# A decoder block on eight cores: filler products of TensorE moved, value arrays of 18 instead of 32 columns per head, and a new order of steps

## The edit

- `s_v` and `c_v` go from 32 to 18 columns per head (`PAIR = 2 * VALUES`). The value product loads and writes 18 columns instead of 32. Only columns 9 to 17 are filled with zeros and column 8 with ones; the fillings no longer wait for one another or for the values.
- `s_v`: ScalarE fills 64x9 columns instead of 2048. `c_v`: GpSimd fills 64x9 and 64x1 instead of 2048 and 64x1.
- Fillers: eleven `warm.0` steps instead of ten, the added one just ahead of the first self-attention scores (`s1.0`); the four `warm.1` steps among the last feed-forward steps are gone.
- A new table. GpSimd does the fillings of `c_qslots` (`fill.0.2`), of `s_v`'s and `c_v`'s ones, and `c_v`'s zeros ahead of the first power (`spow.0`). The mean of the weights (`wsum`, `wcross`, `wmean`) stands in the self-attention of item 0 and 1 instead of in the cross-attention. The turn of items 1 to 3 (`zT.1`) stands ahead of `s2.0` and the projections `v.0` and `kp.0` ahead of the unseen-key strips `s1m.0`. In the feed-forward part the steps of items 2 and 3 are interleaved.

```diff
+PAIR = 2 * VALUES            # VALUES = HD + 1 = 9
 VC = 32
 ORDER_TEXT = """
-warm.0 const.0 warm.0.1 fill.0.3 warm.0.2 warm.0.3 sstats.0 warm.0.4 const.0.1 warm.0.5 const.0.2 aconst.0.1
-aconst.0 spow.0 warm.0.6 warm.0.7 sbase.0 z.0 zT.0 xn.0 hmask.0 s2m.0.1 warm.0.8 sbase.0.1 aconst.0.2 kp.0 sstats.1
-s2m.0 s1m.0 qp.0 warm.0.9 km.0 v.0 qc.0 qm.0 vtake.0 fill.0.2 sbase.0.2 spow.1 s1.0 ctx.0 z.1 kc.0 s1.0.1 s2.0
-kstack.0 s2m.0.2 s2.0.1 s2.0.2 zT.1 smax.0 sneg.0 sneg.0.1 smax.0.1 xn.1 sexp.0.1 ctx.0.1 fill.0 sexp.0 sneg.0.2
...
-fpow.3 xqT.2 fmax.3 square.1 xqtake.2 gate.2 warm.1 gated.1 great.3 hinv.0 inv.3 hfac.0 shift.3 hmax.1 up.2 relu.2
-hgreat.1 xqT.3 square.2 gated.2 hinv.1 hmax.2 xqtake.3 hgreat.2 fprod.3 hinv.2 hfac.1 hshift.0 gate.3 relu.3
-warm.1.1 hfac.2 up.3 square.3 warm.1.2 gated.3 hmax.3 hT.0 htake.0 dn.0 hshift.1 y.0 hgreat.3 hT.1 hshift.2 htake.1
-hinv.3 warm.1.3 hT.2 hfac.3 store.0 htake.2 hshift.3 dn.1 y.1 store.1 hT.3 dn.2 htake.3 dn.3 y.2 y.3 store.2 store.3
+fill.0.2 warm.0 warm.0.1 warm.0.2 warm.0.3 warm.0.4 warm.0.5 const.0 fill.0 const.0.1 fill.0.3 const.0.2 hmask.0
+fill.0.1 sstats.0 spow.0 warm.0.6 warm.0.7 z.0 sstats.1 zT.0 xn.0 sbase.0 sbase.0.1 warm.0.8 kp.0 v.0 spow.1 qp.0
+warm.0.9 km.0 aconst.0.1 aconst.0 qc.0 s1m.0 vtake.0 qm.0 s2m.0.1 kc.0 warm.0.10 s1.0 s1.0.1 s2m.0.2 z.1 s2m.0
+smax.0.1 smax.0 zT.1 s2.0.2 s2.0.1 s2.0 xn.1 aconst.0.2 sbase.1 sbase.1.1 ctx.0 sneg.0.2 ctx.0.1 wsum.0 kp.1 sneg.0
...
+xqT.2 xqtake.2 gated.1 gate.2 relu.2 square.2 centre.3 fmax.3 up.2 fpow.3 great.3
+fprod.2 fprod.3 hfac.0 inv.3 shift.3 hshift.0  xqT.3 xqtake.3 gate.3 gated.2 hmax.1 hgreat.1 hmax.2
+hinv.1 hgreat.2 hinv.2 relu.3 square.3 up.3 hT.0   htake.0 dn.0 hfac.1 hfac.2 gated.3
+ hshift.1 hshift.2 hT.1 hT.2 htake.1 hmax.3 htake.2 y.0 dn.1 hgreat.3 hinv.3 hfac.3
+hshift.3 hT.3 y.1 htake.3 dn.2 dn.3 y.2 y.3 store.0 store.1 store.2 store.3
 """
...
-        s_v = sb("s_v", [128, B, H, VC])
+        s_v = sb("s_v", [128, B, H, PAIR])
-        c_v = sb("c_v", [128, B, H, VC])
+        c_v = sb("c_v", [128, B, H, PAIR])
...
                 if i == 0:
-                    pool.wait_ge(sv_zero, 1)
                     G.memset(s_v[:].rearrange("p b h c -> p (b h) c")[:, :, HD:HD + 1], 1.0).then_inc(sv_ones, 1)
                 elif i == 1:
-                    G.memset(c_v[:].rearrange("p b h c -> p (b h c)"), 0.0).then_inc(cv_zero, 1)
-                    pool.wait_ge(cv_zero, 1)
-                    G.memset(c_v[:].rearrange("p b h c -> p (b h) c")[:, :, HD:HD + 1], 1.0).then_inc(cv_zero, 1)
+                    G.memset(c_v[:].rearrange("p b h c -> p (b h) c")[:, :, VALUES:PAIR], 0.0).then_inc(cv_set, 1)
+                    G.memset(c_v[:].rearrange("p b h c -> p (b h) c")[:, :, HD:HD + 1], 1.0).then_inc(cv_set, 1)
...
-                    nc.scalar.copy(s_v[:].rearrange("p b h c -> p b (h c)"),
-                                   zeros[:].unsqueeze(1).to_broadcast([128, B, H * VC])).then_inc(sv_zero, 1)
+                    nc.scalar.copy(s_v[:].rearrange("p b h c -> p (b h) c")[:, :, VALUES:PAIR],
+                                   zeros[:, 0:VALUES].unsqueeze(1).to_broadcast([128, B * H, VALUES]))\
+                        .then_inc(sv_zero, 1)
...
-                            first = h * VC - odd * VALUES
-                            last = mm(bank["pv"][VC * j:VC * (j + 1), two * S:(two + 1) * S],
-                                      v[:, g].rearrange("p h c -> p (h c)")[:, first:first + VC],
+                            first = h * PAIR - odd * VALUES
+                            last = mm(bank["pv"][VC * j:VC * j + PAIR, two * S:(two + 1) * S],
+                                      v[:, g].rearrange("p h c -> p (h c)")[:, first:first + PAIR],
                                       exp(g, h), start=(odd == 0), stop=(odd == 1), skip_group_check=True)
```

More of the change, by code:

```diff
@@ L53 @@
 ORDER_TEXT = """
-warm.0 const.0 warm.0.1 fill.0.3 warm.0.2 warm.0.3 sstats.0 warm.0.4 const.0.1 warm.0.5 const.0.2 aconst.0.1
-aconst.0 spow.0 warm.0.6 warm.0.7 sbase.0 z.0 zT.0 xn.0 hmask.0 s2m.0.1 warm.0.8 sbase.0.1 aconst.0.2 kp.0 sstats.1
-s2m.0 s1m.0 qp.0 warm.0.9 km.0 v.0 qc.0 qm.0 vtake.0 fill.0.2 sbase.0.2 spow.1 s1.0 ctx.0 z.1 kc.0 s1.0.1 s2.0
-kstack.0 s2m.0.2 s2.0.1 s2.0.2 zT.1 smax.0 sneg.0 sneg.0.1 smax.0.1 xn.1 sexp.0.1 ctx.0.1 fill.0 sexp.0 sneg.0.2
-kp.1 qp.1 s1m.1 s2m.0.3 ctx.0.2 kc.1 km.1 sexp.0.2 s2m.1 qc.1 s2.0.3 sneg.0.3 spv.0 wsum.0 s2m.1.1 s1.1 qm.1 s1.1.1
@@ new lines @@
+warm.0.9 km.0 aconst.0.1 aconst.0 qc.0 s1m.0 vtake.0 qm.0 s2m.0.1 kc.0 warm.0.10 s1.0 s1.0.1 s2m.0.2 z.1 s2m.0
+smax.0.1 smax.0 zT.1 s2.0.2 s2.0.1 s2.0 xn.1 aconst.0.2 sbase.1 sbase.1.1 ctx.0 sneg.0.2 ctx.0.1 wsum.0 kp.1 sneg.0
+sexp.0.2 kc.1 qp.1 km.1 sexp.0 qc.1 qm.1 ctx.0.2 qm.2 v.1 sneg.0.1 wcross.0 km.2 s2m.0.3 sbase.0.2 ctx.0.3 vtake.1
+wmean.0 s1m.1 s2.0.3 s1.1 s2m.1.1 sexp.0.1 sneg.0.3 s1.1.1 smax.1 s2m.1 sexp.0.3 spv.0 spv.0.1 stake.0 smax.1.1
+s2m.1.2 s2.1.1 s2.1 s2.1.2 sneg.1 sexp.1 sOT.0 sneg.1.2 snorm.0 sneg.1.1 sexp.1.1 s1m.2 sexp.1.2 s2m.1.3 s1.2 sOn.0
@@ new lines @@
+s1.2.1 sonT.0 s2m.2 kstack.0 kstack.0.1 km.3 sbase.1.2 s2m.2.1 smax.2 s2.1.3 kstack.0.2 s2.2 s2.2.1 sP.0 sneg.1.3
+sexp.1.3 x1.0 xstats.0 smax.2.1 xpow.0 sneg.2.1 xq.0 sneg.2 sexp.2 spv.1 spv.1.1 s2m.2.3 s1m.3 sexp.2.1 s2.2.3 s1.3
+stake.1 qm.3 sOT.1 xhi.0 xrest.0 xmid.0 xlow.0 snorm.1 s1.3.1 s2m.2.2 s2m.3 s2.3 s2.2.2 sOn.1 sneg.2.3 sneg.2.2
+sonT.1 ctx.0.4 smax.3 sneg.3 sexp.2.3 sP.1 qT.0 sexp.2.2 smax.3.1 spv.2 qtake.0 spv.2.1 x1.1 xstats.1 xpow.1 xq.1
+sexp.3 c1.0 stake.2 qtake.0.1 s2m.3.1 s2m.3.3 s2m.3.2 xhi.1 s2.3.1 cmax.0 xrest.1 wround.0 cmax.0.1 s2.3.3 s2.3.2
@@ new lines @@
+sneg.3.3 sexp.3.3 sOT.2 snorm.2 sneg.3.1 sexp.3.1 xmid.1 sneg.3.2 xlow.1 c1.0.1 sOn.2 cmax.0.2 cmax.0.3 sonT.2 c2.0
+cneg.0.1 sP.2 sexp.3.2 x1.2 xstats.2 cexp.0.1 cneg.0 wround.0.1 xpow.2 cexp.0 qT.1 qtake.1 qtake.1.1 spv.3 spv.3.1
+stake.3 xq.2 c1.1 xhi.2 cmax.1 cmax.1.1 c2.0.1 cneg.0.2 cexp.0.2 sOT.3 cneg.0.3 cpv.0 cexp.0.3 xrest.2 c1.1.1 c2.1
+snorm.3 xmid.2 sOn.3 cneg.1 sonT.3 cexp.1 wround.0.2 xlow.2 cmax.1.3 cmax.1.2 cneg.1.1 qT.2 sP.3 cpv.0.1 wround.0.3
+wround.0.4 cexp.1.1 x1.3 xstats.3 qtake.2 c2.1.1 ctake.0 c1.2 qtake.2.1 cmax.2 xpow.3 xq.3 cneg.1.3 cneg.1.2 cOT.0
@@ new lines @@
+cnorm.0 cexp.1.3 cexp.1.2 wround.0.5 cmax.2.1 xhi.3 cpv.1 cpv.1.1 x2.0 ctake.1 xrest.3 xmid.3 c1.2.1 fstats.0 c2.2
+cneg.2.1 cexp.2.1 cneg.2 cOT.1 cexp.2 xlow.3 fpow.0 cmax.2.2 qT.3 qtake.3 centre.0 c2.2.1 cneg.2.2 cnorm.1 fmax.0
+cmax.2.3 cneg.2.3 great.0 x2.1 c1.3 inv.0 cexp.2.2 fstats.1 cpv.2 cexp.2.3 cpv.2.1 qtake.3.1 shift.0 ctake.2
+centre.1 cmax.3.1 c2.3 xqT.0 cneg.3.1 fpow.1 cOT.2 cmax.3 xqtake.0 cneg.3 cexp.3.1 fmax.1 great.1 cnorm.2 inv.1
+c1.3.1 cexp.3 wround.0.6 cmax.3.3 wround.0.7 wround.0.8 fprod.0 fprod.1 gate.0 cmax.3.2 x2.2 shift.1 relu.0 square.0
@@ new lines @@
+c2.3.1 cneg.3.3 fstats.2 cneg.3.2 up.0 cexp.3.3 fpow.2 xqT.1 cexp.3.2 cpv.3 cpv.3.1 gated.0 xqtake.1 ctake.3
+centre.2 hmax.0 fmax.2 hgreat.0 up.1 gate.1 great.2 cOT.3 hinv.0 inv.2 cnorm.3 shift.2 x2.3 fstats.3 relu.1 square.1
+xqT.2 xqtake.2 gated.1 gate.2 relu.2 square.2 centre.3 fmax.3 up.2 fpow.3 great.3
+fprod.2 fprod.3 hfac.0 inv.3 shift.3 hshift.0  xqT.3 xqtake.3 gate.3 gated.2 hmax.1 hgreat.1 hmax.2
+hinv.1 hgreat.2 hinv.2 relu.3 square.3 up.3 hT.0   htake.0 dn.0 hfac.1 hfac.2 gated.3
+ hshift.1 hshift.2 hT.1 hT.2 htake.1 hmax.3 htake.2 y.0 dn.1 hgreat.3 hinv.3 hfac.3
@@ L256, in build @@
         head_mask_set, strip_set, ident_b_set = sem("head_mask_set"), sem("strip_set"), sem("ident_b_set")
-        sv_zero, sv_ones, cv_zero, slots_zero, ones_set = (sem("sv_zero"), sem("sv_ones"), sem("cv_zero"),
+        sv_zero, sv_ones, cv_set, slots_zero, ones_set = (sem("sv_zero"), sem("sv_ones"), sem("cv_set"),
                                                            sem("slots_zero"), sem("ones_set"))
@@ L433, in ctx @@
                     pool.wait_ge(kn_in, 16)
-                    pool.wait_ge(cv_zero, 2)
                     G.tensor_scalar(c_v[:].rearrange("p b h c -> p (b h) c")[:, :, 0:HD],
@@ L541, in v_take @@
                 act.wait_ge(filled["c"], nth("c", "v", 0, p) + 1)
-                if p == 0:
-                    act.wait_ge(sv_zero, 1)
                 nc.scalar.copy(s_v[:, items_of(p), :, 0:HD].rearrange("p t h d -> p (t h) d"),
@@ L778, in step @@
                             pe.wait_ge(taken["c"], nth("c", "v", 0, GROUP_OF[g]) + 1)
+                            pe.wait_ge(sv_zero, 1)
                             pe.wait_ge(sv_ones, 1)
@@ L781, in step @@
                             pe.wait_ge(k_split, 5)
+                            pe.wait_ge(cv_set, 2)
                     for i in (2 * two, 2 * two + 1):
```

## What the kernel has to compute

```python
# B, S, D = 32, 128, 128; 16 heads of 8; FF = 512
x = x + attn(layernorm(x), gamma, beta, W_qkv, W_out)   # own layernorm, causal, window 32, softmax, W_out, residual
x = x + xattn(layernorm(x), ctx, ctx)                   # keys and values are ctx itself, softmax, no projection
x = x + ffn(layernorm(x), w_gate, w_up, w_down)

def ffn(x, w_gate, w_up, w_down):                       # rows of x to 8 bits, weights to -1, 0, 1 by their mean
    g, u = bitlinear(x, w_gate), bitlinear(x, w_up)
    return bitlinear(square(relu(g)) * u, w_down)
def bitlinear(x, w):
    return act_quant(x) @ weight_quant(w).T
```

## Baseline

| | before |
|---|---|
| median of 3 runs | 74.33 us (73.82 to 75.98) |
| profiled execution, time | 74.15 us |
| profiled execution, span of the slowest core | 72.4 us |
| busy, slowest core (5): TensorE, VectorE, ScalarE, GpSimd | 62.8, 47.8, 45.7, 38.3 us |
| VectorE busy, 44 to 52 us and 52 to 60 us | 7.76 and 7.69 us |
| TensorE busy, 4 to 16 us | 11.88 us |

### One profiled run, no edit

One profiled execution on the slowest core, in us unless ns is written; L12 is line 12 of the kernel. 1 busy time (PEld: TensorE's weight loads), 2 busy tenths in 40 slices (PEclk: granted clock), 3 DMA queues, 4 the chain that ended last, 5 costly groups with the idle time before them and its releaser, 6 DMA issues.

```text
span 72.4 us, 2547 instructions; the slowest of 8 cores (68.7 to 72.4 us)
## 1 busy us (share of the span) xinstructions
PE 62.8 (87%) x1004; PEld 39.2 (54%) x1004; DVE 47.8 (66%) x149; ACT 45.7 (63%) x94; POOL 38.3 (53%) x83
## 2 busy tenths in 40 slices
PE   2999999999999999999999999999988815794940
PEld 0324634962568667596687687686656301253620
DVE  2326596900063095296938989999999999996640
ACT  5469320457309446794898959879688386659630
POOL 5792890006999246947673241978976845100000
PEclk9999999999999999999999999999999999559998
DMA  0739954552000200000000000000000000000112
GB/s 2 198 67 320 289 171 105 92 95 46 0 9 17 55 9 0 0 0 9 0 18 5 0 0 9 0 0 0 9 0 0 9 0 0 0 0 0 36 38 70
DMA packets 2955, 3.04 MB, mean 42 GB/s; under 512 B 256, under 2 KB 2688, under 8 KB 2944
## 3 DMA queue, kind: packets, MB, share of 16 engines
q1 hardware_dynamic: 2944, 2.89, 15.6%
HBM read 1.84 MB, written 0.26 MB: 29 GB/s over the span
## 4 chain that ended last, share of the span: by engine, by line
PE 60%; DVE 28%; issue 5%; ACT 3%; DVEq 0%
DVE c_neg L1002 10%; PE bank_pv L812 8%; PE bank_pv L789 7%; PE bank_p L759 5%; PE bank_p L680 4%; PE bank_p L714 3%; PE bank_a L829 3%; PE bank_p L700 3%; PE bank_b L829 3%; PE bank_p L684 2%; PE bank_a L900 2%; PE bank_b L857 2%; ACT hT L614 2%; PE bank_c L759 2%; PE bank_c L714 2%
## 5 line engine op out<-in xcount | busy, mean ns | idle before, releaser
L1002 DVE TENSOR_REDUCE c_neg<-bank_p 128x4 bf16<-128x512 f32 x16 | 10.5, 681 | 0.5 <-PE bank_p L729 0.5
L995 DVE TENSOR_REDUCE s_neg<-bank_p 128x8 bf16<-128x512 f32 x8 | 5.1, 685 | 7.9 <-PE bank_p L680 7.9
L577 ACT ACTIVATE c_exp<-bank_p 128x512 f32<-128x512 f32 x16 | 9.0, 599 | 1.4 <-PE bank_p L759 1.3
L577 ACT ACTIVATE s_exp<-bank_p 128x512 f32<-128x512 f32 x11 | 6.3, 599 | 3.0 <-PE bank_p L759 3.0
L812 PE MATMUL bank_pv<-zeros 128*128 128x512 bf16 x14 | 6.9, 593 | 1.4 <-DVE zeros L925 1.4
L680 PE MATMUL bank_p<-s_km,s_q 32*32 32x256 f32 x96 | 6.2, 444 | 0.0
L411 POOL TENSOR_TENSOR s_km<-s_k,head_mask 128x512 f32<-128x512 f32 x3 | 3.1, 1042 | 5.8 <-ACT s_k L538 5.8
L759 PE MATMUL bank_p<-ident_b,c_neg 128*128 128x128 bf16 x64 | 5.8, 221 | 0.1
L714 PE MATMUL bank_p<-s_qm,s_k 32*32 32x256 f32 (+1 forms) x88 | 5.7, 390 | 0.0
L789 PE MATMUL bank_pv<-c_exp,c_v 128*32 128x128 f32 x128 | 5.1, 278 | 0.3 <-ACT c_exp L577 0.3
L569 ACT COPY c_q<-bank_a 128x512 bf16<-128x512 bf16 x8 | 4.7, 590 | 0.4 <-PE bank_a L867 0.3
(11 more groups left out here) (158 smaller groups left out, 172.1 us busy)
## 6 DMA issues: line engine op xcount, KB each, us to landing
w<-in_w_second SPq DMA_DIRECT2D x1, 832.0 KB, 7.6
c_k<-c_kparts SPq DMA_DIRECT2D x12, 64.0 KB
c_kT<-in_ctx_t SPq DMA_DIRECT2D x1, 256.0 KB, 5.8
c_kn<-in_ctx_k SPq DMA_DIRECT2D x1, 256.0 KB, 8.3
out<-y_out SPq DMA_DIRECT2D x4, 64.0 KB, 1.6
w<-in_w_first SPq DMA_DIRECT2D x1, 193.0 KB, 2.6
x_in<-in_x SPq DMA_DIRECT2D x1, 192.0 KB, 4.4
x_in<-in_x SPq DMA_DIRECT2D x1, 64.0 KB, 1.8
```

The costliest lines, as they stand in the source:

```text
L577: nc.scalar.activation(exp[:, g % 2, i, :], bank[name][:], ACT.Exp, scale=SCALE)\
L995: V.tensor_reduce(s_neg[:, g, i * 2 * HPC:(i + 1) * 2 * HPC], bank[name][:].rearrange("p (j k) -> p j k", k=NEAR), AX.X, ALU.max, negate=T ...
L1002: V.tensor_reduce(c_neg[:, g, i * HPC:(i + 1) * HPC], bank[name][:].rearrange("p (j k) -> p j k", j=HPC), AX.X, ALU.max, negate=True).then ...
```

## Measured

The edit saved 5.0% of the run time.

The ratio of the times after to before is 0.9496, 95% interval 0.942 to 0.957: faster by 5%, from 74.33 us to about 70.6 us (74.33 x 0.9496). The profiled execution after took 70.32 us, with a slowest span of 68.6 us instead of 72.4. The ratio leaves out eleven of the thirteen executions after, in each of which one to three cores took 71.5 to 71.9 us and the whole 73.2 to 73.6 us; over all thirteen the medians are 74.66 us before and 73.57 after.

A forecast was written before the change was run, and what follows sets the result against it. TensorE was taken to bound the kernel up to about 30 us, VectorE to about 60, then a serial tail. 74.3 - 1.2 + 0.4 - 0.5 - 0.6 + 0.7 gave about 73.1 us, range 71.0 to 75.2.

The forecast's parts named there:

- the tail: End of the kernel: dropped fillers take 0.6 us off the chain, a clock rising less often adds 0.7 us.
- the early gain: Before cross-attention: added filler and denser order may keep TensorE's level on some slow cores, 1.2 us off the slowest.
- The delay through GpSimd: Fillings ahead of the first power delay the first normalisation by 1 us; about 0.4 us reaches the end.
- Narrow arrays: Narrow fillings and weight loads lie beside the path: no gain.
- Weight means: Moving them out of VectorE's saturated part (44.37 to 45.13) takes 0.7 us off, of which 0.5 us survives.
- The rival on the slow side: Later first normalisation, longer TensorE starting gap, every core late, tail at 0.50: 76 us; slower by over 2%, 0.16.

The follow-up runs named there:

- the new start and the old rest: Changed kernel with its new order only up to the first value product, then the order of before with tail fillers; four executions took 72.84 to 75.5 us.

## Review

### Why the prediction was wrong, and where it was right

The forecast was 73.1 us, 71.0 to 75.2; the change brought 74.33 us to about 70.6 (ratio 0.9496). The direction was right. The failing step was the tail, booked as no gain; the early gain was undersized as well, for executions in which no core rises late.

**Main cause.** In the profiled executions the slowest core went from 72.4 to 68.6 us. Of these 3.8 us, 2.8 lie ahead of the first cross-attention maximum (33.4 to 30.6 us), where the K projection of items 1 to 3 took 1.59 us at TensorE's lower level before and 0.88 at the higher one after; 0.4 lie between the first and last maximum (20.0 to 19.6) and 0.6 in the tail, from the last of these maxima to the end (19.0 to 18.4). The slowest core before was one that rose late but had the short tail; five other cores had a tail of 20.4 to 20.5 us, two of them with an early part as good as any, and those could not get below 70.5 us. Both had to go: on such a core (2) the tail gave 2.0 of 2.9 us.

**The 5% is not what most executions give.** A core rises late when TensorE has not yet reached its higher level by the K projection of items 1 to 3. In the profiled execution after (70.3 us) none did, and in one more (71.1 us) no core took over 69.3 us. In the other eleven of thirteen, one to three cores took 71.5 to 71.9 us, often alone on their die, with a granted clock over the span of 0.948 to 0.953 on all of them but one (0.891). None of these was traced. But a traced core that rose late, with one early filler less, took 70.8 us at 0.952, and the early part of a late core (33.4 us, with four fillers put back into the tail) plus the stretch from the first to the last maximum (the block) and the tail after (19.6 and 18.4) make an estimated 71.4 us. So the late rise most likely still happens in most executions, and there the early part gains nothing: a late core took 72.4 us before and 71.5 to 71.9 after, which is block and tail. The medians of all thirteen differ by 1.1 us (74.66 and 73.57). That this lies near the forecast does not bear out its sum, which has the early part gain 1.2 us and the tail none.

**The early level: right mechanism, too small.** The prediction read from the first maxima (29.8 to 33.5 us) and the K projection (0.88 to 1.59 us) that the slow cores lost their time to TensorE's lower level, and took 1.2 us off for a filler and a denser order. Between the profiled executions it was 2.8. With ten of the eleven early fillers left out and all else of the change kept, the K projection took 1.40 to 1.59 us on all eight cores and the first maxima came at 31.9 to 34.3 us instead of 29.4 to 30.6: the level is the cause, and it needs the early fillers. The Trainium skill, "TensorE: Matmul & The Clock Gate", Part 1 on the clock gate, says that "the default state is throttled, and activity releases the throttle"; these durations agree.

**Which part keeps the level: the order, not the added filler, and only against falling back.** The added filler, ahead of the first scores, is not what seven cores live on: without it they kept the level and began their maxima at 29.0 to 29.8 us, 29.4 on average against 29.8 for the eight cores with it. Cores lacked the level at the K projection for two reasons, and the order bears on one. On a core that had the level before and then fell back (core 0), TensorE waited 0.96 us for the masked keys and was busy for only 1.06 of the 2 us from 8 to 10; its level then dropped. On core 1 after it was busy for 1.88 of them, with the strips and the filler moved into that wait, and stayed up. First core 0 before, then core 1 after (stretch, then busy us of TensorE, its weight loads, VectorE, ScalarE and GpSimd, then granted clock, DMA share, GB/s):

```profile
8.00:10.00 2.00, 1.06 (x41) 0.58 (x44) 2.00 (x7) 0.43 (x2) 1.66 (x3) 1.00 0.83 273
10.00:12.00 2.00, 1.48 (x45) 0.99 (x23) 2.00 (x4) 0.00 (x0) 1.79 (x3) 0.72 0.26 68
```

```profile
8.00:10.00 2.00, 1.88 (x53) 0.86 (x53) 1.89 (x5) 0.52 (x3) 1.89 (x4) 1.00 0.83 284
10.00:12.00 2.00, 2.00 (x47) 1.14 (x34) 1.70 (x3) 1.26 (x3) 1.92 (x5) 1.00 0.07 20
```

The order's share is not proven by an experiment that changes nothing else. What stands for it is a count over four profiled executions, 32 cores, with the old start and four with the new start and at least ten fillers. With the old start seven cores fell back (one was up again by the projection), after waits for the masked keys of 0.86 to 1.39 us; with the new start that wait is 0.35 us at most and no core fell back. The late rise is another matter: four of 32 cores with the old start and three of 32 with the new had not had the level by the K projection, too few to tell apart. TensorE was busy without a break on these cores from 8 to 10 us (2.00 or 1.98 of 2 us). Why one core rises late and another, with the same instructions, does not is open.

**The delay through GpSimd: right size, price not measured.** The fillings moved ahead of the first power were to delay the first normalisation by 1 us, 0.4 us of it reaching the end. The power starts 0.9 us later (3.45 to 4.36 us). But cores that held their level began their maxima at 29.4 to 30.6 us after and 29.8 to 30.1 before, and the best is 0.4 us earlier. The delay is not seen at the end; no run put the fillings back alone.

**Narrow arrays: booked as nothing, 0.2 to 0.3 us in the block.** With the arrays alone changed, under the old table, the block went from 20.0 to 19.7 or 19.8 us. The ratio of 0.9914 (0.985 to 0.9975) would make it 0.6 us, but rests on one of ten executions. In that stretch TensorE's busy time fell from 19.4 us to 19.0 and 19.2 on the two cores read and the median weight load of the value product from 109 to 98 ns; GpSimd's filling of `c_v` shrank from 1.80 to 0.61 us, but did not stand on the chain that was read. Which of these handed the gain on was not isolated.

**Weight means: right direction, 0.3 us at most.** 0.5 us was to survive out of a VectorE called saturated. In the block before, VectorE was busy for 17.6 of 20.0 us and TensorE for 19.4. With the new start, which holds the means, and the old rest, VectorE's work in the block was 0.8 us less (17.5 to 16.7) but the block only 0.3 us shorter (19.7 to 19.4), and the same table moves `c_v`'s filling out of it too. No run moved the means alone, and with the new later part the block is 19.6.

**The tail: the step that failed.** The prediction took off 0.6 us for fillers and charged 0.7 us for a level that would rise less often, because tails with the level were 1.5 us shorter (18.9 against 20.4). That 1.5 us was mostly the fillers' own cost. The prediction read the fillers from a core on which the level came back, where the third takes 0.21 us; at the lower level TensorE was on the chain, and three fillers of 0.43 us stood on it. Removing all four under the old order with the narrow arrays brought the tail from 20.4 to 20.7 us on seven cores (19.1 on one) to 19.0 to 19.5 us on every core. Putting fillers into the new tail made it 19.7 to 20.0 us on four cores and 18.2 to 18.3 on four where the level came back, against 18.4 to 18.8 with none: 1.3 us lost or at most 0.2 to 0.6 won. The remaining 0.6 to 0.7 us (19.0 to 19.5 down to 18.4 to 18.8) is the new order of the last steps, which the prediction left out of its sum altogether. What the tail is worth shows where the early gain stood without it: with the new start and the old rest, fillers included, the best of four executions took 72.84 us, 1.5 us below before and close to the 1.2 us forecast; the whole change is 2.2 us below that. It is one execution, and so an indication.

**The rival on the slow side** (a longer gap at the start, all cores rising late, 76 us) did not happen: the gap ahead of the first turn was 0.48 us after on core 3, and all eight cores of the profiled execution had the level by the K projection. It did describe what happens without the fillers: K projection 1.40 to 1.59 us on every core, but an early part (31.9 to 34.3 us) that with the shorter tail gave 73.1 to 74.4 us and not 76.

### What to carry to other kernels

Read the same instruction's duration on every core before you read the chain of the slowest: a spread of 0.88 to 1.59 us for one projection says that the clock level has a part in which core ends last. Then look at the spans of every execution, not of the profiled one alone: here a change that looks like 5% in two executions of thirteen is 1.1 us in the median, because the slowest of eight cores decides and one that rises late is enough. Tell cores that rise late from cores that fall back; only the second was gone with the denser order. Fillers pay where TensorE would be idle anyway, as at the start (2.5 to 3.7 us here), and cost their full length where it is on the chain, as in this tail (three times 0.43 us). When two groups of cores differ in clock and in length, ask how much of the difference is the work that was put there to hold the clock, before you charge its removal with the whole.

### What the runs showed of the hardware

- The same instructions at the same start, in one execution, reached the higher level at different times on different cores: before, cores 1, 5 and 7 all began the 128x128 K projection of item 0 at 6.05 us and took 0.63 to 0.64 us for it (0.49 us on cores 0, 2, 3 and 6), and by items 1 to 3 core 7 was at 0.88 and cores 1 and 5 still at 1.59. The Trainium skill, "TensorE: Matmul & The Clock Gate", Part 1 on the clock gate, calls the number of slow products at a start variable from run to run; here it varies between cores of one run too.
- The granted clock read 1.00 over the first 16 us of a core (5, before) whose K projection took 1.59 us instead of 0.88. In the tail the same column agreed with the durations: 0.50 with turns of 0.85 us.
- A level once reached was lost on core 0 before after 0.96 us in one wait, busy for 1.06 of 2 us: 0.72 was granted in the 2 us that followed and 0.50 in the next 2.
